# Residual sums of batches 0 to 10 as adding transfers from GpSimd, and five B products on GpSimd in each of these batches

### Which function is being tuned?

```python
def _selective_scan(u, dt, A, Bm, Cm, D):
    dA = jnp.exp(dt[..., None] * A)
    dBu = (dt * u)[..., None] * Bm[:, :, None, :]
    ...
    _, h = jax.lax.associative_scan(combine, (dA, dBu), axis=1)   # h[l] = dA[l] * h[l-1] + dBu[l]
    y = jnp.einsum('blds,bls->bld', h, Cm)
    return y + u * D
...
x = x + _layernorm(_L0_attn_ref(_layernorm(x, axis=-1), ...), axis=-1)   # first residual sum: x1
x = x + _layernorm(_L0_ffn_ref(_layernorm(x, axis=-1), ...), axis=-1)    # second residual sum: o
```

### Which lines change?

In batches 0 to 10 (`BY_ADD` = 11) the two residual sums are no longer `tensor_tensor` instructions of GpSimd, but transfers from SBUF to SBUF that GpSimd issues and that add to their destination (`accum_op=ALU.add`, 256 KB each). Their semaphores count 16 for a transfer, and alternate between two; batches 11 and later keep the instruction and a third semaphore. In batches 1, 3, 5, 7 and 9 GpSimd makes the B product of state 3 as well, which VectorE made before. The first sum is placed one step earlier. The second sum also waits for the first.

```diff
+BY_ADD = UNITS - 5
...
-    "dtu": (-6, 0), "x1_add": (30, 0), "out_add": (71, 0),
+    "dtu": (-6, 0), "x1_add": (29, 0), "out_add": (71, 0),
...
 def by_pool(t):
-    return t > 0 and t % S in POOL_STATES and (t // S % 2 == 0 or t % S != POOL_STATES[1])
+    return t > 0 and t % S in POOL_STATES and (t // S < BY_ADD or t // S % 2 == 0 or t % S != POOL_STATES[1])
...
+        x1_made = [sem(f"x1_made{i}") for i in range(3)]
+        out_made = [sem(f"out_made{i}") for i in range(3)]
...
+        def sum_ready(engine, sems, u):
+            if u >= 0:
+                engine.wait_ge(*((sems[2], u - BY_ADD + 1) if u >= BY_ADD else (sems[u % 2], 16 * (u // 2 + 1))))
...
             def load_x(u):
-                wait(sp, x1_made, u - X_RING + 1)
+                sum_ready(sp, x1_made, u - X_RING)
...
                 u = unit_at("out_store", t)
                 if u is not None:
-                    sp.wait_ge(out_made, u + 1)
+                    sum_ready(sp, out_made, u)
...
                 u = unit_at("x1_add", t)
                 if u is not None:
                     pool.wait_ge(x1_scaled, u + 1)
                     x_ready(pool, u)
-                    nc.gpsimd.tensor_tensor(x1[:, u % X1_RING], x1[:, u % X1_RING], xr[:, u % X_RING],
-                                            ALU.add).then_inc(x1_made, 1)
+                    if u < BY_ADD:
+                        nc.gpsimd.dma_start(x1[:, u % X1_RING], xr[:, u % X_RING],
+                                            accum_op=ALU.add).then_inc(x1_made[u % 2], 16)
+                    else:
+                        nc.gpsimd.tensor_tensor(x1[:, u % X1_RING], x1[:, u % X1_RING], xr[:, u % X_RING],
+                                                ALU.add).then_inc(x1_made[2], 1)
                 u = unit_at("out_add", t)
                 if u is not None:
                     pool.wait_ge(o_scaled, u + 1)
-                    nc.gpsimd.tensor_tensor(o[:, u % 2], o[:, u % 2], x1[:, u % X1_RING],
-                                            ALU.add).then_inc(out_made, 1)
+                    sum_ready(pool, x1_made, u)
+                    if u < BY_ADD:
+                        nc.gpsimd.dma_start(o[:, u % 2], x1[:, u % X1_RING],
+                                            accum_op=ALU.add).then_inc(out_made[u % 2], 16)
+                    else:
+                        nc.gpsimd.tensor_tensor(o[:, u % 2], o[:, u % 2], x1[:, u % X1_RING],
+                                                ALU.add).then_inc(out_made[2], 1)
```

More of the change, by code:

```diff
@@ L288, in mamba_sandwich @@
         x_scaled = sem("x_scaled")
-        x1_scaled, x1_made, f_made = sem("x1_scaled"), sem("x1_made"), sem("f_made")
-        key_squared, o_scaled, out_made = sem("key_squared"), sem("o_scaled"), sem("out_made")
+        x1_scaled, f_made = sem("x1_scaled"), sem("f_made")
+        x1_made = [sem(f"x1_made{i}") for i in range(3)]
+        key_squared, o_scaled = sem("key_squared"), sem("o_scaled")
+        out_made = [sem(f"out_made{i}") for i in range(3)]
         def x_ready(engine, u):
             engine.wait_ge(x_in[u % X_RING], 16 * (u // X_RING + 1))
+        def sum_ready(engine, sems, u):
+            if u >= 0:
+                engine.wait_ge(*((sems[2], u - BY_ADD + 1) if u >= BY_ADD else (sems[u % 2], 16 * (u // 2 + 1))))
         def bc_ready(engine, t):
@@ L591, in side_work @@
                     act.wait_ge(drained[bank_of("outproj", u)], count_of("outproj", u))
-                    wait(act, out_made, u - X1_RING + 1)
+                    sum_ready(act, out_made, u - X1_RING)
                     normalize(x1[:, u % X1_RING], v, ATTN_POINT[u], 0, x1_scaled)
@@ L595, in side_work @@
                 if u is not None:
-                    act.wait_ge(x1_made, u + 1)
+                    sum_ready(act, x1_made, u)
                     if u > 0:
@@ L838, in side_work @@
                 if u is not None:
-                    dve.wait_ge(x1_made, u + 1)
+                    sum_ready(dve, x1_made, u)
                     statistics(x1[:, u % X1_RING], 4, bn_mid, MID_POINT[u])
@@ L954, in _ @@
             dve.wait_ge(late_rstd, 1)
-            dve.wait_ge(out_made, u - X1_RING + 1)
+            sum_ready(dve, out_made, u - X1_RING)
             for j in range(TILES):
```

### What did one profiled run look like?

The page is one execution under the profiler, slowest core; times in us unless marked ns, Lnnn a source line. Parts: engine busy times, 40 slices in busy tenths (PEclk is TensorE's granted clock), DMA queues, the critical chain, the costliest instruction groups (busy, mean ns, idle before and its releaser), DMA issues.

```text
span 894.5 us, 9262 instructions
## 1 busy us (share of the span) xinstructions
PE 827.9 (93%) x2462; PEld 398.2 (45%) x2462; DVE 875.2 (98%) x925; ACT 720.6 (81%) x1233; POOL 842.9 (94%) x411
## 2 busy tenths in 40 slices
PE   8989989999999999999999999999999999988996
PEld 5434434453444535344353444435344353433543
DVE  6999999999999999999999999999999999999997
ACT  5887878878888888888788788887888788877776
POOL 2998999999999999999999999999999999999994
PEclk9999999999999999999999999999999999999999
DMA  4645444454454454454454544455454444554521
GB/s 130 221 156 188 144 160 169 156 201 144 155 194 155 166 174 162 163 191 163 140 195 157 201 156 153 156 184 163 172 166 162 155 172 154 172 172 150 180 70 36
DMA packets 55797, 144.39 MB, mean 161 GB/s; under 512 B 5146, under 2 KB 22594, under 8 KB 55746
## 3 DMA queue, kind: packets, MB, share of 16 engines
q1 hardware_dynamic: 54098, 143.78, 47.8%
q10 hardware_dynamic: 1648, 0.03, 0.1%
HBM read 138.55 MB, written 5.24 MB: 161 GB/s over the span
## 4 chain that ended last, share of the span: by engine, by line
DVE 41%; issue 25%; POOL 16%; ACT 12%; PE 3%; DMA 2%; DVEq 0%; POOLq 0%; ACTq 0%; SPq 0%
DVE h L911 26%; POOL prod L418 11%; DVE dbu L804 9%; ACT da L721 3%; POOL dbu L429 3%; ACT hn L528 2%; POOL dtu L437 2%; ACT L544 2%; ACT dt L497 2%; DVE bn L794 1%; DVE yg L815 1%; DMA bc<-bc_scratch 1%; ACT L548 1%; PE y_acc L1087 1%; ACT dtu_ps L574 1%
## 5 line engine op out<-in xcount | busy, mean ns | idle before, releaser
L418 POOL TENSOR_TENSOR prod<-h,bc 128x1024 f32<-128x1024 f32 x253 | 593.8, 2374 | 32.1 <-DVE h L911 31.8
L911 DVE TENSOR_TENSOR_SCAN h<-da,dbu 128x512 f32<-128x512 f32 x512 | 594.3, 1206 | 7.2 <-ACT da L721 5.8
L1087 PE MATMUL y_acc<-prod,ident 128*128 128x512 f32 x1020 | 480.1, 600 | 29.3 <-POOL prod L418 29.0
L721 ACT ACTIVATE da<-dt,neg_a 128x512 f32<-128x512 f32 x512 | 348.3, 686 | 142.6 <-DVE h L911 140.9
L1087 PEld LDWEIGHTS y_acc<-prod,ident 128*128 128x128 f32 x1020 | 184.8, 190 | 263.3 <-issue 180.8
L804 DVE TENSOR_TENSOR dbu<-dtu_ps,bc 128x1024 f32<-128x1024 f32 x183 | 219.9, 1203 | 0.2 <-DMA bc<-bc_scratch 0.2
L429 POOL TENSOR_TENSOR dbu<-dtu,bc 128x1024 f32<-128x1024 f32 x71 | 168.4, 2372 | 0.0
L1173 PE MATMUL misc<-hT,tap_wT 128*128 128x512 f32 (+1 forms) x240 | 115.9, 597 | 4.6 <-ACT hT L497 2.7
L1173 PEld LDWEIGHTS misc<-hT,tap_wT 128*128 128x128 f32 x240 | 44.4, 190 | 65.7 <-issue 49.3
L1126 PE MATMUL misc<-xz,xp_wT 128*128 128x512 f32 x60 | 29.6, 616 | 15.9 <-ACT gates L677 14.6
L437 POOL TENSOR_TENSOR dtu<-dt,xz 128x1024 f32<-128x1024 f32 x15 | 35.6, 2371 | 0.0
(11 more groups left out here) (192 smaller groups left out, 749.8 us busy)
## 6 DMA issues: line engine op xcount, KB each, us to landing
bc<-bc_scratch SPq DMA_DIRECT2D x127, 1024.0 KB, 5.2
xr<-in_L_attn_x SPq DMA_DIRECT2D x16, 256.0 KB, 2.9
out<-o SPq DMA_DIRECT2D x15, 256.0 KB, 5.0
bc_scratch<-low SPq DMA_DIRECT2D x16, 64.0 KB, 4.9
bc<-bc_scratch SPq DMA_DIRECT2D x1, 512.0 KB, 4.3
h<-in_L_attn_in_proj_w SPq DMA_DIRECT2D x2, 128.0 KB, 3.6
out<-v SPq DMA_DIRECT2D x2, 128.0 KB, 1.8
out_w<-in_L_attn_out_proj_w SPq DMA_DIRECT2D x1, 128.0 KB, 4.0
```

The source lines that it names most:

```text
L418: nc.gpsimd.tensor_tensor(prod[:, t % PROD_RING], h[:, t % H_RING], c_row(t), ALU.mult).then_inc(prod_made, 1)
L721: nc.scalar.activation(da[:, half], dt[:, u % 2, half], ACT.Exp, scale=neg_a[:, half, s:s + 1]).then_inc(da_made, 1)
L911: nc.vector.tensor_tensor_scan(h[:, t % H_RING, half], da[:, half], dbu[:, t % DBU_RING, half], 0.0, ALU.mult, ALU.add).then_inc(scanned, 1)
L1087: last = nc.tensor.matmul(y_acc[:, half], ident[:], prod[:, t % PROD_RING, half], start=False, stop=(s == S - 1 or (t, half) == (STEPS - 2 ...
```

### What were the times without the change?

| | before |
|---|---|
| median of 3 runs | 896.88 us (896.71 to 897.47) |
| the profiled execution's own time | 896.4 us |
| its span in the profile | 894.5 us |
| DVE busy | 875.2 us (98%) |
| POOL busy | 842.9 us (94%) |
| PE busy | 827.9 us (93%) |
| ACT busy | 720.6 us (81%) |
| granted TensorE clock | 0.997 |
| bytes moved | 144.39 MB, 161 GB/s over the span |

### What was predicted before the run?

The prediction took VectorE to set the pace, with GpSimd almost level: -6.0 us on VectorE, some 1.5 us given back where GpSimd lacks slack, so -4.5 us to 892.4 us, range 889.5 to 900.0.

### Did it help?

The edit hardly moved the run time (-0.24%).

| | before | after |
|---|---|---|
| median | 897.41 us (20 runs) | 895.03 us (20 runs) |
| ratio, 95% interval | | 0.9976 [0.9969, 0.9983] |
| span of the profiled execution | 894.5 us | 892.7 us |
| DVE busy | 875.2 us | 870.4 us |
| DVE idle (span less busy) | 19.3 us | 22.3 us |

The change gains 0.24%, 897.41 - 895.03 = 2.4 us, where 4.5 us were forecast. VectorE lost 4.8 us of busy time, and got back 3.0 us of idle time.

The account below looks back on a forecast made before the run.

Parts of the forecast that it names:

- VectorE sets the pace, and each moved product is worth 1.2 us: Batches 1, 3, 5, 7 and 9: five B products taken from VectorE, the pace-setting engine, save 5 x 1.203 us = 6.0 us.
- The hold of an issue: Time one adding transfer's issue occupies GpSimd in batches 0 to 10: estimated 0.8 to 1 us, below the add it replaces.
- The way to 904 us: Strongest way to slower: an issue holds GpSimd 1.6 us, a batch takes 54.1 us, 11 batches; slower had 0.26.
- The transfers' latency should be hidden: Adding transfers land in time: a 256 KB x load takes 2.9 us, mid statistics come five states after the first sum.
- The sum: The forecast's total: -6.0 us on VectorE, some 1.5 us given back, so -4.5 us, giving 892.4 us.
- Some 1.5 us given back where GpSimd has no slack left: Part of VectorE's 6.0 us saving expected to be lost where GpSimd has no slack left: some 1.5 us.
- GpSimd with five products and the adds: GpSimd's work in a batch with five B products, before the two adds are taken away: about 53.5 us.

### Why the prediction had the right sign and too large a gain

**The main cause, as measured.** Five B products left VectorE, which sets the pace, and about half of that came back as waiting for B and C rows: the first-sum transfer is issued in the same moment as a load of rows and stretches it from about 5.2 us to between 5.8 and 6.2 us (once from 6.0 to 7.3 us), and VectorE needs those rows 5.8 us after their load's issue in nine of eleven places. In the profiled execution VectorE's busy time fell by 4.8 us and its wait for rows rose from 0.2 to 2.9 us; the measured gain is 2.4 us, where 4.5 us were forecast. When VectorE made its products of states 4 and 5 from rows already there, and the transfers stayed, the gain over the kernel before was 0.56% (ratio 0.9944 [0.9932, 0.9957]), 5.0 us. With only a quarter of each first-sum transfer it was 0.48% (0.9952 [0.9938, 0.9965]). The changed kernel beside them had 0.998 [0.997, 0.999]. The first of these two kernels uses the wrong B rows for two states, the second leaves out three quarters of the first sum.

**VectorE sets the pace, and each moved product is worth 1.2 us: nearly right.** The prediction took five times the mean record of such a product, 1.203 us, so 6.0 us. The next instruction of VectorE starts 1.12 us after such a product does, since a record overlaps the next one. So the term is nearer 5 x 1.12 = 5.6 us. The 5.0 us gained without the need of late rows can't decide it: their interval, 3.9 to 6.1 us, holds both.

**The hold of an issue: right in what it decided, and too high.** The prediction estimated 0.8 to 1 us for each transfer issued by GpSimd, with no measured row to bear it. The records of the issues show 0.8 us for the first sum and 1.0 us for the second, but the next product starts 0.61 us after a first-sum issue. GpSimd kept its slack: it still waited 11.7 us for VectorE in 600 us, against 12.2 us before. The way to 904 us that was named, a hold of 1.6 us, did not occur.

**"The transfers' latency should be hidden": this step failed.** It was argued from a plain 256 KB load, which lands in 2.9 us. The adding transfer of the same size lands in 7.3 us. Its consumers did have the time, as did SyncE: placing the load of x and the store of o later took away all 144 us of SyncE's waits for transfers and moved nothing (895.17 us against 895.56 us). What the step left out was the neighbour on the DMA engines: the load of rows in flight at the same time, and how little slack VectorE has for it at its product of state 4. The sum put this at nothing, and it measured about 2.5 us: with the transfer cut to a quarter the kernel took 893.11 us, against 895.56 us. The Trainium skill ("DMA: Bandwidth & Descriptors", section "Anatomy of one DMA — SWDGE (gpsimd) path") fits a transfer issued by GpSimd with 2.0 us plus its bytes at 436 GB/s, an estimate of 2.6 us for 256 KB. An adding transfer from SBUF to SBUF took 7.3 us here, and the measurement decides.

**"Some 1.5 us given back where GpSimd has no slack left": wrong in size and in reason.** About 2.5 to 3.2 us were given back, at VectorE's wait for rows: this is what came back in the two runs that took the contention or the need away. GpSimd's lack of slack, which the prediction named, shows when the fifth product is moved without the transfers: 896.43 us against 897.66 us, a gain of 0.1% with an interval that touches 1.0. For seven batches GpSimd then waited only 0.6 us in all, and a batch took 53.5 us, as the prediction reckoned for GpSimd with five products and the adds; with the transfers, and without the need of late rows, it took 53.0 us. So the adding transfers are what makes most of the products' gain usable, though alone they made the kernel slower (898.81 us against 897.66 us). The two halves don't add: one makes room on GpSimd, the other uses it.

### What carries over to other kernels?

When an engine's instruction becomes a transfer, look up which other transfers are issued at the same moment and how long after that their data are needed; here a load with about 0.6 us of slack came too late beside a neighbour of a quarter of its size, and a plain load moved closer did as much as an adding transfer. Work taken off an engine also brings forward the moment at which it needs its next data. The transfers that freed the helper engine cost 1.4 us by themselves; they paid only with work moved from the limiting engine into the room. For an instruction's worth on a saturated engine, take the distance between starts, not the mean duration.

### What did the runs show of the hardware beyond that?

- An adding transfer of 256 KB from SBUF to SBUF landed in 7.3 us (7.2 to 8.1), one of 64 KB in 5.8 us, and a plain load of 256 KB in 3.0 us.
- Of a first-sum transfer's 7.3 us, 4.7 to 5.0 us passed until its first packet moved; with 64 KB it was 3.8 to 4.7 us.
- Its issue held GpSimd for 0.61 us (0.81 us the first time), where an add of the same data took 1.29 us.
- Products on GpSimd behind a first-sum issue have longer records (2.56 us at 443.79 us, against 2.36 us), and yet two of them take 448.41 - 443.79 = 4.62 us from start to start, as two took before (447.91 - 443.29 us); from the mean of 2433 ns against 2374 ns alone one would read a slowdown that isn't there.
